# Splitting GpSimd's remainder of a pair's probabilities into three operations

**Profile.** One profiled execution on the slowest core, in us unless ns is written; L12 is line 12 of the kernel. 1 busy time (PEld: TensorE's weight loads), 2 busy tenths in 40 slices (PEclk: granted clock), 3 DMA queues, 4 the chain that ended last, 5 costly groups with the idle time before them and its releaser, 6 DMA issues.

```text
span 1228.2 us, 22809 instructions
## 1 busy us (share of the span) xinstructions
PE 1087.4 (89%) x7400; PEld 940.7 (77%) x7400; DVE 773.4 (63%) x2293; ACT 602.8 (49%) x1441; POOL 615.9 (50%) x688
## 2 busy tenths in 40 slices
PE   3677787676779999999999999999999977999995
PEld 3455565455668998999898989999999966888884
DVE  3789778776676566566656565665566776334446
ACT  3466465453455666666565656665665541111110
POOL 1588667663454463445345444544463533544544
PEclk9799898878889999999999999999999988999998
DMA  7121102002100110111001001101000010111101
GB/s 250 57 69 44 51 17 73 17 1 99 53 35 1 53 35 2 52 34 51 0 34 51 32 2 51 34 1 50 34 0 1 9 45 26 52 52 51 51 1 69
DMA packets 36919, 50.37 MB, mean 41 GB/s; under 512 B 4835, under 2 KB 26225, under 8 KB 35827
## 3 DMA queue, kind: packets, MB, share of 16 engines
q1 hardware_dynamic: 36240, 49.27, 11.9%
q10 hardware_dynamic: 614, 0.29, 0.1%
HBM read 44.10 MB, written 5.24 MB: 40 GB/s over the span
## 4 chain that ended last, share of the span: by engine, by line
PE 60%; DVE 8%; ACT 4%; issue 3%; POOL 1%; DVEq 0%; ACTq 0%; POOLq 0%
PE bank L166 19%; PE bank L167 19%; PE bank L168 19%; PE bank L1429 2%; ACT prob L1598 1%; DVE q_sum L1699 1%; DVE q_sum L1694 1%; ACT q_rot L1565 1%; ACT q_rot L1564 1%; DVE pT_lo L1730 1%; DVE turn_tok L1217 1%; DVE post_six L1199 1%; DVE XT_lo L1287 1%; DVE acc L1217 0%; POOL prob L1875 0%
## 5 line engine op out<-in xcount | busy, mean ns | idle before, releaser
L166 PE MATMUL bank<-XT_hi,w_hi 128*128 128x256 f32 x768 | 221.3, 288 | 4.4 <-DVE XT_lo L1287 4.4
L167 PE MATMUL bank<-XT_lo,w_hi 128*128 128x256 f32 x768 | 218.1, 284 | 0.0
L168 PE MATMUL bank<-XT_hi,w_lo 128*128 128x256 f32 x768 | 217.9, 284 | 0.0
L166 PEld LDWEIGHTS bank<-XT_hi,w_hi 128*128 128x128 f32 x768 | 146.7, 191 | 4.6 <-DVE XT_lo L1287 4.6
L168 PEld LDWEIGHTS bank<-XT_hi,w_lo 128*128 128x128 f32 x768 | 146.5, 191 | 0.0
L167 PEld LDWEIGHTS bank<-XT_lo,w_hi 128*128 128x128 f32 x768 | 146.5, 191 | 0.0
L1598 ACT ACTIVATE prob<-prob,neg_max 128x128 f32<-128x128 f32 (+1 forms) x256 | 113.3, 445 | 67.2 <-DVE neg_max L1718 67.2
L1875 POOL TENSOR_SCALAR prob<-prob,row_inv 128x128 f32<-128x128 f32 (+1 forms) x256 | 137.9, 556 | 4.5 <-DVE row_inv L1726 4.5
L1867 POOL TENSOR_TENSOR q_rot<-q_rot,sin 128x512 f32<-128x512 f32 x64 | 82.3, 1286 | 86.0 <-ACT q_rot L1565 86.0
L414 POOL TENSOR_TENSOR prob_lo<-prob,prob_hi 128x768 f16<-128x768 f32 x64 | 105.1, 1644 | 28.4 <-ACT prob_hi L565 28.4
L1863 POOL TENSOR_TENSOR k_rot<-k_rot,sin 128x256 f32<-128x256 f32 x32 | 23.6, 738 | 176.0 <-ACT k_rot L1565 176.0
(11 more groups left out here) (192 smaller groups left out, 3249.7 us busy)
## 6 DMA issues: line engine op xcount, KB each, us to landing
wo_raw<-in_wo_dram SPq DMA_DIRECT2D x9, 1024.0 KB, 4.8
ffn_raw<-in_ffn_w_dram SPq DMA_DIRECT2D x11, 768.0 KB, 4.3
w_raw<-in_w_dram SPq DMA_DIRECT2D x8, 1024.0 KB, 6.3
q_aug<-q_bounce SPq DMA_DIRECT2D x112, 64.0 KB, 2.4
w_raw<-in_w_dram SPq DMA_DIRECT2D x8, 512.0 KB, 4.4
q_bounce<-q_stage SPq DMA_DIRECT2D x16, 192.0 KB, 1.9
X<-in_x_dram SPq DMA_DIRECT2D x4, 512.0 KB, 9.1
out_dram<-X SPq DMA_DIRECT2D x8, 256.0 KB, 2.0
```

Source lines behind the costliest of these rows:

```text
L166: pe.matmul(out, lh, rh, start=first, stop=False)
L167: pe.matmul(out, lh, rl, start=False, stop=False)
L168: return pe.matmul(out, ll, rh, start=False, stop=last)
```

**Old kernel.**

| what | value |
|---|---|
| median of 3 runs (lowest to highest) | 1234.76 us (1229.36 to 1237.43) |
| the profiled execution: its own time, its span | 1229.99 us, 1228.2 us |
| busy over the span: PE, DVE, ACT, POOL | 89%, 63%, 49%, 50% |
| busy in 150 to 200 us (within layer 0): PE, DVE, ACT, POOL | 42.26, 41.48, 31.89, 35.68 of 50 us |
| L414, `prob_lo`: count, first and last start, median of one | 64, 50.3 and 281.4 us, 1642 ns |
| L159, `x_tok` (norm applied, 128 x 512): min, median, max of 16 | 525, 544, 4143 ns |
| L159, `y` (the same on another tile): min, median, max of 16 | 540, 1053, 3192 ns |
| idle of TensorE's weight load until L414 | 11.6 us in 4 waits |

**Computes.**

```python
def _layernorm(x, axis=-1, eps=1e-05):
    m = jnp.mean(x, axis=axis, keepdims=True)
    v = jnp.var(x, axis=axis, keepdims=True)
    return (x - m) / jnp.sqrt(v + eps)

# _L0_attn_ref, NUM_HEADS = 32, HEAD_DIM = 16
q = (hidden_states @ Wq).reshape(b, s, NUM_HEADS, HEAD_DIM)
kv = hidden_states @ Wkv
k, v = (kv[..., :HEAD_DIM], kv[..., HEAD_DIM:])
scores = jnp.einsum('bqhd,bkd->bhqk', q, k) * scale
scores = jnp.where(causal[None, None], scores + bias[None], -jnp.inf)
attn = jax.nn.softmax(scores, axis=-1)
out = jnp.einsum('bhqk,bkd->bqhd', attn, v).reshape(b, s, h)
return out @ Wo
...
x = x + _layernorm(_L0_attn_ref(_layernorm(x, axis=-1), L0_attn_Wq, L0_attn_Wkv, L0_attn_Wo), axis=-1)
x = x + _layernorm(_L0_ffn_ref(_layernorm(x, axis=-1), L0_ffn_W, L0_ffn_bias, L0_ffn_A, L0_ffn_Bf, L0_ffn_coeffs, L0_ffn_scales), axis=-1)
x = x + _layernorm(_L1_attn_ref(_layernorm(x, axis=-1), L1_attn_Wq, L1_attn_Wk, L1_attn_Wv, L1_attn_Wo), axis=-1)
x = x + _layernorm(_L1_ffn_ref(_layernorm(x, axis=-1), L1_ffn_W_gate, L1_ffn_W_up, L1_ffn_W_down), axis=-1)
```

**Change tried.** The one GpSimd subtraction of 768 columns becomes three of 256 columns each over the same buffers, one after the other with no wait between. Each raises the semaphore `lo_out` by one, so the two waits on it (ScalarE's before it overwrites `prob`, TensorE's before the product with the values) count in threes. The norms stay where they were, on VectorE.

```diff
     def pool_prob_lo(pl, p):
         pl.wait_ge(hi_out, p + 1)
         if p >= 4:
             pl.wait_ge(pv_done, p - 3)
-        pl.tensor_tensor(prob_lo[:, p % 4, :], prob[:, p % 3, :], prob_hi[:, p % 4, :], ALU.subtract).then_inc(lo_out, 1)
+        pl.tensor_tensor(prob_lo[:, p % 4, 0:TB], prob[:, p % 3, 0:TB], prob_hi[:, p % 4, 0:TB], ALU.subtract).then_inc(lo_out, 1)
+        pl.tensor_tensor(prob_lo[:, p % 4, TB:2 * TB], prob[:, p % 3, TB:2 * TB], prob_hi[:, p % 4, TB:2 * TB], ALU.subtract).then_inc(lo_out, 1)
+        pl.tensor_tensor(prob_lo[:, p % 4, 2 * TB:PW], prob[:, p % 3, 2 * TB:PW], prob_hi[:, p % 4, 2 * TB:PW], ALU.subtract).then_inc(lo_out, 1)
...
     def act_exp(act, p, part):
         act.wait_ge(ready, p + 1)
         if part == 0 and p >= 3:
-            act.wait_ge(lo_out, p - 2)
+            act.wait_ge(lo_out, 3 * (p - 2))
...
     def pe_pv(pe, p):
         b = p // PAIRS
-        pe.wait_ge(lo_out, p + 1)
+        pe.wait_ge(lo_out, 3 * (p + 1))
```

**Outcome.** Run time went up by 0.73%.

The kernel with three parts takes 1239.66 us (median of 17 runs, 1235.33 to 1245.03), the kernel before, run beside it, 1231.67 us (17 runs). The ratio is 1.0073, 95% interval 1.0055 to 1.0091: 8.0 us slower.

What follows compares the result with a forecast made beforehand. No single engine was taken to bound layer 0; VectorE was busiest, then TensorE and GpSimd. GpSimd's 5.5 us plus held norms' 1 us, given as 6 us or a little less, led to 1240 us, range 1223 to 1251.

Steps and rivals of the forecast that it cites:

- its two terms, 5.5 and 1: Layer 0: 5.5 us from GpSimd's added time reaching the path, 1 us from VectorE's norms held longer.
- The added time of GpSimd: Three parts add 0.26 us per pair, 16.6 us over 64 pairs; a third of the pairs reach the path, 5.5 us.
- How much of the held norms shows: One lengthened subtraction before each of 21 norms, 0.26 us each, 5.5 us of VectorE; a fifth shows, 1 us.
- Whether a norm gets in between the parts: At GpSimd's seams in layer 0: three parts hold VectorE as long as one operation did, or a little longer.
- the norm that I read: VectorE norm begun at 202.83 us, ended at 206.37, after three gapless GpSimd operations; got in at neither boundary.
- The rival, that shorter parts open a door to VectorE: Each norm waits for one 0.6 us part; some 17 us of VectorE return, 1224 us; faster by over 1%: 0.11.

Runs made afterwards that it cites:

- free norms: Layer 0's norms also write out an unused accumulator: 1204.16 us on the kernel before, 1207.87 us with three parts, 1219.43 us with six parts.

**Why the prediction came out as it did.**

The total came out within half a microsecond, and that is luck. The prediction was 1240 us, 5 us more than the kernel before as first measured by three runs (1234.76 us); the kernel took 1239.66 us, 8.0 us more than the kernel before measured beside it by 17 (1231.67 us). The starting value was 3.1 us too high and the forecast slowdown about 3 us too small. The sum was also loose: its two terms, 5.5 and 1, make 6.5 us and not "6 us or a little less". The direction and GpSimd's added time were right, one term was far too small, and what was said of the seams held for half of the norms.

**The main cause.** Splitting GpSimd's subtraction into three operations that follow each other without a pause did two things. It made GpSimd's own work longer, from 105.1 to 124.8 us over 64 pairs, and it kept VectorE's norms standing still longer, 46.8 us for 32 norms against 43.0.

That GpSimd's own time reaches the end was measured. With norms in a form that GpSimd can't hold, six parts cost 15.3 us over one operation (1219.4 against 1204.2 us), clear of noise. Three parts cost 3.7 us (1207.9 us), which is not clear of noise by itself; in proportion to six parts it would be 6.1.

What the held norms cost in this change is worked out. Pauses around one unsplit subtraction took 11.0 us from the norms and 10.7 from the kernel, and norms that can't be held took 17.7 and 27.5. At 1.0 to 1.6 us for one, the 3.8 us more of norms that the profile shows are worth 3.7 to 5.9.

So each accounts for something near half of the 8.0 us, and how they divide is not settled. That they add was not tested separately, and the 3.8 us come from one profiled execution of each kernel. Whether TensorE's clock has a share in the price of a held norm was not separated either: between 50 and 270 us it was granted 0.89 before, 0.88 with three parts, and 0.91 to 0.93 in the kernels with free norms.

**The added time of GpSimd: right.** I took a part of 256 columns to advance GpSimd by 0.62 us, and three to add 0.26 us for each pair, 16.6 us in all. The parts start 0.62 to 0.63 us apart, and GpSimd's time for them grew by 18.1 us where the norms don't hold it up, by 19.7 in the change itself. I let 5.5 us of it reach the end; the runs put that at 3.7 to 6.1.

**How much of the held norms shows: wrong.** I expected the norms to stand still 5.5 us longer and a fifth of it, 1 us, to show. They stood 3.8 us longer, and at the price that the pauses and the free norms showed, at least 1.0 us for one, all of it counted: 3.7 us or more in place of 1. VectorE makes the row maxima that TensorE waits for, in the same ordered list of work as the norms. TensorE's transpose of the maxima waits for `neg_max`, the tile that they are in. Its waits between 40 and 290 us, before and then after the change (us in total, times, longest us):

```profile
PE bank L927 <- DVE neg_max L700: 26.2, 10, 5.3
```

```profile
PE bank L929 <- DVE neg_max L702: 30.1, 10, 6.1
```

With norms that can't be held and one operation it is 15.2 us. The trace before already held what I needed: these waits and the norms of up to 4.1 us. I had filed VectorE's standing time under slack, without following it to its readers.

**Whether a norm gets in between the parts: half right.** I expected none to, from a norm that was held through two seams. Eight norms of the pipeline were held through every seam they met, up to six, for as long as 4.40 us; eight others got in ahead of a part, in one case 0.81 us in all where it had been 1.16 before. So the three parts moved the luck of single norms in both directions: one went from 1.07 to 4.23 us, another from 4.14 to 0.68. The sum rose a little. The trace before already showed both: besides the norm that I read, one that passed the first seam and got in at the second, ahead of a subtraction that followed without a pause and took 1.81 us instead of 1.64 (an answer for each engine):

```profile
66.45 1.64 POOL L414 TENSOR_TENSOR prob_lo<-prob,prob_hi 128x768 f16<-128x768 f32 x1
68.05 0.66 POOL L403 TENSOR_TENSOR q_stage<-q_rest,q_stage 128x256 bf16<-128x256 f32 x1
68.68 1.81 POOL L414 TENSOR_TENSOR prob_lo<-prob,prob_hi 128x768 f16<-128x768 f32 x1
```

```profile
67.93 1.07 DVE L159 TENSOR_SCALAR x_tok<-X,ln_mv,ln_rstd 128x512 f32<-128x512 f32 x1
```

**The rival, that shorter parts open a door to VectorE,** failed for this kernel and holds for a neighbour of it. Its premise was right, that held norms are worth much: when each part waited for the one before to finish, the norms fell to 23.0 us and the kernel to 1212.7 us, 27 us below the three parts without a pause. What was missing was the pause, 0.12 us each from start to start, and not the size of the operation alone: pauses around the unsplit subtraction gave 1221.0 us.

The Trainium skill says (SBUF — State Buffer, "Who interferes with whom") that VectorE in its two-port mode and GpSimd share a pair of ports, that whoever issues first has it for the whole instruction, and that the form of `tensor_scalar` that writes out its accumulator doesn't use the pair. The traces agree on the last: all 32 norms of that form took 0.78 to 0.81 us under any GpSimd work. By the rule of the whole instruction a norm would wait for one part, 0.66 us at most. The trace with three parts shows one that took 4.40 us and was held to the end of the seventh operation in a row. The measurement decides: in eight places of that trace the norm waited for the whole run of operations without a pause, and not for one instruction.

**What to carry to other kernels.**

When one engine can hold another, measure the hold from its start to the end of the whole run of back-to-back operations, and follow the held engine to whoever waits for it: here a microsecond of held VectorE was worth a microsecond of the kernel or somewhat more. Splitting the holder's operation adds a fixed cost (0.28 us for two more GpSimd operations) and may leave the hold as it was; a real pause at the seams, 0.12 us for a wait on the engine's own last semaphore, is what let the other in. Better still is a form of the held operation that doesn't compete, even a slower one, where one computes the same.

**What the runs showed of the hardware that I had not expected.**

- A VectorE norm of 0.54 us stood still through seams of GpSimd operations in eight places of one trace, up to seven operations in a row and 4.40 us. At other seams of the same two lines it got in at once. What decides between the two isn't settled: neither the number of the seam nor where in GpSimd's operation the norm began sorts them, and no run was made for it.
- A GpSimd wait on the semaphore of its own operation just before left 0.08 us of idle time and cost 0.12 us from start to start. With it between three parts, the longest of 32 norms took 1.41 us in place of 4.40.
- Shorter operations let some norms in sooner and others not. With six parts of 128 columns (0.43 us each) nine of ten `x_tok` norms in the pipeline took 0.75 us or less, while with three parts six of ten took 0.89 us or less and four took 3.95 us or more. The `y` norms went the other way, from 21.4 to 26.3 us in all.
- GpSimd's idle time ahead of the subtraction, waiting for ScalarE, fell with free norms from 22.5 us (one operation) to 12.8 (three parts) and to 6.0 (six parts), so the slack was being used up. By the medians the first 18.1 us of added GpSimd time cost 3.7 us and all 45.4 us cost 15.3; that the cost grows faster than the time is not shown, since the 3.7 is not clear of noise.
